# A four-layer transformer kernel: first rows by group without an opening barrier, and keys and values of the grouped-query layer made ahead

### What does this kernel compute?

```python
# layer 0
q = _ln(latents, sa_ln_g, sa_ln_b)
x = latents + _mha(q, q, sa_in_w, sa_in_b, sa_out_w, sa_out_b)
qc = _ln(x, ca_q_ln_g, ca_q_ln_b)
kv = _ln(tokens, ca_kv_ln_g, ca_kv_ln_b)
x = x + _mha(qc, kv, ca_in_w, ca_in_b, ca_out_w, ca_out_b)
return _fuse_moe(x, moe_ln_g, moe_ln_b, router_w, router_b, e_fc1_w, e_fc1_b, e_fc2_w, e_fc2_b)
...
# layer 2
h = _rmsnorm(hidden_states, ln1_w)
kv = _rmsnorm(kv_states, ln1_w)
q = (h @ Wq).reshape(bsz, q_len, NH, HD).transpose(0, 2, 1, 3)
k = (kv @ Wk).reshape(bsz, k_len, NKV, HD).transpose(0, 2, 1, 3)
v = (kv @ Wv).reshape(bsz, k_len, NKV, HD).transpose(0, 2, 1, 3)
...
q = _apply_rope(q, cos_q, sin_q)
k = _apply_rope(k, cos_k, sin_k)
...
hidden = residual + attn
residual = hidden
x = _rmsnorm(hidden, ln2_w)
x = jax.nn.silu(x @ Wgate) * (x @ Wup) @ Wdown
return residual + x
...
# layer 3
xn = layer_norm(x, ln_gamma, ln_beta)
q = xn @ bit_quant(Wq).T + bq
k = context @ bit_quant(Wk).T + bk
v = context @ bit_quant(Wv).T + bv
...
```

### Which lines change?

The rows of x are loaded group by group and the barrier after the opening is gone; engines wait for what they need. In both sixteen-head programs the first group is centred on VectorE, and in the second the context is turned and projected ahead of the rows. The router's sets are six instead of five with the last steps reordered, and three of its pairs are centred on VectorE. Before the expert stage only one weight is fetched ahead of the first rows, and the gates are made in that stage. Keys and values of nine context blocks are made at the end of the first sixteen-head program, written to main memory during the expert stage, and read back in the grouped-query layer; those of the other seven are made at the start of that layer.

```diff
+        wkv2 = view(l2w + 10240, [C, 2 * D])
...
+        EARLY = 9
+        LATER = B - EARLY
+        RING = 8
+        kv_kept = view(4096, [EARLY, 2 * D])
+        kv_in = view(0, [RING, 2 * D])
...
-        with nc.Block(no_gpsimd_drain=True) as block:
...
-
-        end_turn()
+        N_CONST = 9
+
+        def first_rows(sp):
+
+            for g in range(G):
+                sp.dma_start(xres[:, g * GB:(g + 1) * GB, :], A["x"].rearrange("b p d -> p b d")[:, g * GB:(g + 1) * GB, :])\
+                    .then_inc(ld_x[g], 16)
+                if g == 0:
+                    sp.dma_start(w_sa[:], A["w_sa"].rearrange("(c p) n -> p c n", p=P)).then_inc(ld["sa"], 16)
+
...
@@ -312,14 +327,16 @@
             for n, t in (("ca", w_ca), ("l1", w_l1), ("l3", w_l3)):
                 sp.dma_start(t[:], A["w_" + n].rearrange("(c p) n -> p c n", p=P)).then_inc(ld[n], 16)
 
+            sp.wait_ge(M["const"], N_CONST)
             for k in range(ZEROS):
                 sp.dma_start(xs_dram.rearrange("(p r) d -> p (r d)", p=P)[:, k * ZN:(k + 1) * ZN], zeros)\
                     .then_inc(ld["zeros"], 16)
+            sp.dma_start(wkv2, A["wkv2"].rearrange("(c p) n -> p c n", p=P)).then_inc(ld["wkv"], 16)
             sp.dma_start(down_bias, A["fc2b"]).then_inc(ld["fc2b"], 16)
...
@@ -571,7 +602,11 @@
                     in_b.append(("v0", g))
                     in_c.append(("v1", g))
                 if pair_out(t) is not None:
-                    in_c.append(("y", pair_out(t)))
+                    (in_c if router is None or t < LATE else in_b).append(("y", pair_out(t)))
+                if t >= LATE:
+                    turns = [("rx", q) for q in routed("turn", t)]
+                    results = [("re", t)] if has_results(t) else []
+                    in_c += results + turns if t < N + 1 else turns + results
                 if t == 1 and len(stages) > 1:
...
+                    def keys_values(n):
+                        if n == 0:
+                            pe.wait_ge(M["p_ok"], N)
+                            pe.wait_ge(M["wkv_ok"], C)
+                            turn_keys(0)
+                        if n + 1 < EARLY:
+                            turn_keys(n + 1)
+                        pe.wait_ge(M["cxT_ok"], n + 1)
+                        for k in range(2):
+                            for c in range(C):
+                                nc.tensor.matmul(S[n % 4][:, k * P:(k + 1) * P], wkv2[:, c, k * P:(k + 1) * P], ctx_turned[:, n % 2, c, :],
+                                                 start=(c == 0), stop=(c == C - 1))
+                        for c in range(C):
+                            ins = nc.tensor.matmul(S[n % 4][:, D:2 * D], ctx_turned[:, n % 2, c, :], wkv2[:, c, D:2 * D],
+                                                   start=(c == 0), stop=(c == C - 1))
+                        ins.then_inc(M["kv_full"], 1)
+
+                    def raw_group():
+                        turn_ctx("hc0", 0)
+                        turn_ctx("hc1", 0)
+                        await_moved(pe, ("hc0", 0))
+                        await_moved(pe, ("hc1", 0))
+                        project("k0", 0, D, cT_a)
+                        project("k1", 0, D + P, cT_a)
+                        turn("hx0", 0, x_rows, M["hx_ok"], GB)
+                        turn("hx1", 0, x_rows, M["hx_ok"], GB)
+                        values("v0", 0)
+                        values("v1", 0)
+                        await_moved(pe, ("hx0", 0))
+                        await_moved(pe, ("hx1", 0))
+                        project("q0", 0, 0, hT_a)
+                        project("q1", 0, P, hT_a)
+
+                    if first_program:
+                        pe.wait_ge(M["const"], N_CONST)
+                    if not raw_first:
...
                     for t in range(-5, END):
-                        g, phase = group_at(t)
+                        if raw_first and t == -5:
+                            raw_group()
+                            value_bias(0, banks[4], M["row_full"])
+                        g, phase = group_at(t) if t >= -1 or not raw_first else (NG, 0)
...
+                        if LATE <= t < N + 1:
+                            routed_results(t)
+                            routed_turns(t)
+                        if t >= N + 1:
+                            routed_turns(t)
+                            routed_results(t)
+                        for n in early_keys(t):
+                            keys_values(n)
                     if router is not None:
                         router.totals(pe, claim_home(pe, ("rt", 0))).then_inc(full(("rt", 0)), 1)
+                        for n in last_keys():
+                            keys_values(n)
...
                         router.act_gates(act)
+                        for n in last_keys():
+                            keys_values(n)
...
+                            if g == 0:
+                                pool.sem_inc(M["rstd_ok"], 1)
+                                continue
...
                     for t in range(END):
                         for q in routed("stats", t):
-                            router.centre(pool, link, q)
+                            if q < router.ON_VECTOR:
+                                router.centre(pool, nc.gpsimd, link, q)
+                            elif q + 1 < B // 2:
+                                router.late_rstd(pool, link, q)
+                        if router is not None and t + 1 == router.slots["stats"][-1]:
+                            router.late_rstd(pool, link, B // 2 - 1)
                         for k in routed_sets("place", t):
                             router.scatter(pool, k)
...
+                            if first_program:
+                                dve.wait_ge(ld["small"], 16 * 8)
+                                dve.wait_ge(M["const"], N_CONST)
...
+                            dve.wait_ge(M["rstd_ok"], 1)
+                            for j in range(GB):
+                                nc.vector.tensor_scalar(xn_a[:, j, :], xres[:, j, :], mv[:, 0, j, 0:1], rstd[:, 0, j:j + 1],
+                                                        ALU.subtract, ALU.mult).then_inc(M["hx_ok"], 1)
...
+                            if q >= router.ON_VECTOR:
+                                router.centre(dve, nc.vector, link, q)
+                        if t >= LATE:
+                            take_results(t)
...
+                        if router is not None and t == router.slots["logits"][-1]:
+                            router.shift(dve, link)
                     if router is not None:
                         router.block_tables(dve, link, await_job(dve, ("rt", 0)))
-                        router.dve_gates(dve, link)
...
             slots = {
                 "stats": [20, 22, 24, 26, 28, 30, 32, 34],
                 "turn": [23, 24, 25, 27, 29, 31, 33, 35],
-                "logits": [26, 26, 28, 28, 32, 32, 34, 36],
+                "logits": [26, 26, 28, 28, 30, 32, 34, 36],
             }
 
-            sets = [(0, 4), (4, 4), (8, 4), (12, 2), (14, 2)]
+            sets = [(0, 4), (4, 4), (8, 2), (10, 2), (12, 2), (14, 2)]
             set_slots = {
-                "rank": [26, 28, 32, 34, 36],
-                "choose": [27, 29, 32, 34, 36],
-                "count": [28, 30, 33, 35, 37],
-                "place": [28, 30, 33, 35, 37],
+                "rank": [26, 28, 30, 32, 34, 36],
+                "choose": [27, 29, 30, 32, 34, 36],
+                "count": [28, 30, 31, 33, 35, 37],
+                "place": [28, 30, 31, 33, 35, 37],
             }
+
+            ON_VECTOR = 5
+            keys_in = {}
...
             def first_loads(self, sp):
                 sp.wait_ge(M["tables"], 1)
-                for j in range(2):
-                    load_up(sp, j)
-                    load_down(sp, j)
+                load_up(sp, 0)
                 sp.wait_ge(M["tables"], 2)
                 sp.wait_ge(M["scattered"], 16 * 2 * B)
-                for j in range(2):
-                    load_rows(sp, j)
-
-            def dve_gates(self, dve, link):
+                load_rows(sp, 0)
+                load_rows(sp, 1)
+                load_up(sp, 1)
+
...
             def _(sp):
+                load_down(sp, 0)
+                load_down(sp, 1)
...
+            @block.gpsimd
+            def _(pool):
+                for n in range(EARLY):
+                    pool.wait_ge(M["y_ok"], 2 * n + 1)
+                    nc.gpsimd.dma_start(kv_dram[n], kv_kept[:, n, :]).then_inc(kv_stored, 16)
+                pool.wait_ge(kv_stored, 16 * EARLY)
+
...
+        def await_keys(eng, b):
+
+            if b < LATER:
+                eng.wait_ge(M["kv_moved"], b + 1)
+            else:
+                eng.wait_ge(ld_kv[b % RING], 16 * ((b - LATER) // RING + 1))
+
+        KEYS_BEFORE = {-3: [0, 1, 2], -2: [3, 4], -1: [5, 6]}
```

(97 more changed lines are left out.)

256 lines of the change are left out of this document (184 added, 72 removed).

### What does the profiler show before the change?

One profiled execution on the slowest core, in us unless ns is written; L12 is line 12 of the kernel. 1 busy time (PEld: TensorE's weight loads), 2 busy tenths in 40 slices (PEclk: granted clock), 3 DMA queues, 4 the chain that ended last, 5 costly groups with the idle time before them and its releaser, 6 DMA issues. The chain is left out here.

```text
span 1466.0 us, 34284 instructions
## 1 busy us (share of the span) xinstructions
PE 1292.3 (88%) x13938; PEld 1055.7 (72%) x13938; DVE 674.8 (46%) x1410; ACT 621.1 (42%) x1444; POOL 399.1 (27%) x517
## 2 busy tenths in 40 slices
PE   3899999983499999996888579999999999878997
PEld 1666666663489999995576468888888888655665
DVE  3577777774231000003373356455454453336666
ACT  1444545420244455552412036556455564324442
POOL 5224445156000000003630044334334242142200
PEclk9999999985699999997966789999999999889999
DMA  9900000011589999993700000000000000000000
GB/s 347 416 9 2 2 2 2 2 41 61 202 293 327 328 324 335 327 328 117 259 2 2 2 2 1 2 2 1 1 1 2 2 1 1 1 0 2 17 16 30
DMA packets 83325, 139.67 MB, mean 95 GB/s; under 512 B 5345, under 2 KB 63713, under 8 KB 83041
## 3 DMA queue, kind: packets, MB, share of 16 engines
q1 hardware_dynamic: 78816, 128.07, 24.9%
q0 software_dynamic: 3072, 8.39, 1.6%
q10 hardware_dynamic: 1280, 1.01, 0.2%
HBM read 108.36 MB, written 29.10 MB: 94 GB/s over the span
## 5 line engine op out<-in xcount | busy, mean ns | idle before, releaser
L1344 ACT ACTIVATE w_ca<-scores,fc1b 128x128 f32<-128x128 f32 x312 | 113.7, 367 | 139.5 <-PE scores L1300 119.5
L873 ACT ACTIVATE reg<-scores 128x1024 f32<-128x1024 f32 x96 | 93.0, 1021 | 145.7 <-PE scores L663 145.3
L1300 PEld LDWEIGHTS scores<-reg 128*128 128x128 f32 x1248 | 148.0, 195 | 4.6 <-issue 2.6
L1300 PE MATMUL scores<-reg 128*128 128x128 f32 x1248 | 148.5, 278 | 2.1 <-issue 1.1
L1310 PE MATMUL bank<-reg,w_ca 128*128 128x256 f32 x624 | 141.1, 380 | 0.3 <-DVE small L1358 0.3
L943 DVE TENSOR_REDUCE reg<-scores 128x8 f32<-128x1024 f32 x96 | 113.0, 1219 | 61.0 <-PE scores L653 61.0
L2042 ACT ACTIVATE reg<-reg,mx 128x128 f32<-128x128 f32 x256 | 99.2, 389 | 83.8 <-DVE mx L2222 83.5
L1367 DVE TENSOR_TENSOR reg<-bank,reg 128x256 f32<-128x256 f32 x39 | 16.6, 425 | 239.9 <-PE bank L1310 227.7
L1310 PEld LDWEIGHTS bank<-reg,w_ca 128*128 128x128 f32 x624 | 115.7, 190 | 14.3 <-DVE small L1358 0.3
L2131 POOL TENSOR_TENSOR reg<-reg,rden 128x512 f32<-128x512 f32 x64 | 66.5, 1040 | 210.8 <-DVE rden L2227 210.7
L1958 PE MATMUL scores<-reg 128*128 128x128 f32 x1024 | 122.4, 279 | 0.5 <-ACT reg L2065 0.5
(11 more groups left out here) (258 smaller groups left out, 2288.9 us busy)
## 6 DMA issues: line engine op xcount, KB each, us to landing
reg<-in_fc SPq DMA_DIRECT2D x78, 1024.0 KB, 7.6
expert_rows<-reg SPq DMA_DIRECT2D x36, 480.0 KB, 14.4
reg<-expert_rows SPq DMA_DIRECT2D x39, 128.0 KB, 6.1
expert_rows<-reg SPq DMA_DIRECT2D x39, 128.0 KB, 6.8
xres<-in_x SPq DMA_DIRECT2D x1, 2048.0 KB, 11.7
ctxr<-in_ctx SPq DMA_DIRECT2D x1, 2048.0 KB, 8.7
w_l<-in_w_l SPq DMA_DIRECT2D x2, 1024.0 KB, 12.3
out<-xres SPq DMA_DIRECT2D x8, 256.0 KB, 2.7
```

The lines of the kernel that those rows point to most:

```text
L873: ins = nc.scalar.activation(PT2[:, t % 2, 2 * half:2 * half + 2, :, :, :].rearrange("p r s c q -> p (r s c q)"), scores4[:, 2 * half:2 * ...
L1300: ins = nc.tensor.matmul(S[n % 4][:, 0:P], up_w8[j % 2][:, c, f * P:(f + 1) * P], xbT[:, j % 2, c, :], start=(c == 0), stop=(c == C - 1))
L1344: nc.scalar.activation(h1[:, j % 2, f, :], S[n % 4][:, 0:P], ACT.Gelu, bias=fc1b[:, bass.ds(e * FC + f, 1)]).then_inc(M["fc1_free"], 1)
```

### How fast was the old version?

| what | value |
|---|---|
| time, median of 3 (range) | 1470.95 us (1467.69 to 1471.15) |
| profiled execution: its time, its span | 1467.82 us, 1466.0 us |
| busy share of the span: PE, PEld, DVE, ACT, POOL | 88%, 72%, 46%, 42%, 27% |
| first work after the opening barrier | 13.56 us |
| last scatter issued in the first sixteen-head program | 369.44 us |
| first TensorE work of the expert stage | 384.11 us |
| first statistics and first scores of the grouped-query layer | 843.35 and 858.98 us |
| first statistics of the second sixteen-head program | 1296.39 us |

### What did the forecast say?

The prediction asked what keeps TensorE idle in four stretches and took TensorE as the grouped-query layer's bound. Savings of 5 (opening), 10 (routing's end), 16 (grouped-query) and 5 (last program) sum to 36 of 1470.95 us: 1435, range 1418 to 1456.

### What happened to the run time?

The edit cost 0.88% of the run time.

The changed kernel takes 1484.21 us (median of 7, 1481.97 to 1485.72); beside it the kernel before took 1471.05 us (median of 8). The ratio is 1.0088, with a 95% interval from 1.0077 to 1.01: 13 us slower, where 36 us faster had been forecast. The profiled execution took 1484.28 us and its span is 1482.5 us, 16.5 longer than the span before.

What follows compares the result with a forecast made beforehand.

Steps and rivals of the forecast that it cites:

- the opening: Kernel start: with four row blocks centred on VectorE, TensorE's turns start near 17 us instead of 22.25, 5 us less.
- routing's end: TensorE's idle 370 to 380 us before the expert stage: scatters and weight fetches rearranged, nine sets filling in, 10 us less.
- the grouped-query layer: TensorE-bound layer: 32 us less work in fifteen batches, against delays of about 9 and waits of perhaps 7; net 16 less.
- the last program: Second sixteen-head program, first scores 23 us after its start: turning the context while rows are centred saves 5 us.
- done meanwhile: Last program: the context's turning, which waited for centred rows, is done during that wait, saving 5 us.
- to fill a gap: Routing's end: nine key and value sets, about 2.4 us each, fill much of the time freed there; 10 us less remains.
- its way to end slower: Nine sets hold the barrier 15 us past today's start, grouped-query steps softmax-bound, seven sets cost 20: 1480 us; slower 0.05.
- earlier places and one weight instead of four: Routing's end: these, with shorter sets, should end TensorE's idle stretch some 15 us sooner.
- The waits opened by shorter filling work: Grouped-query layer, between softmax steps: shorter filling work opens waits of perhaps 7 us, counted against the gain.

### Why was the prediction wrong?

Four stretches were forecast to gain: the opening 5 us, routing's end 10, the grouped-query layer 16 and the last program 5. In the profiles the opening gained 5.2 and the grouped-query layer 6.4, but routing's end lost 14 and the last program 13.7.

**The main cause of the measured loss is where TensorE makes one small product.** The forecast for the last program was that turning the context "done meanwhile" saves 5 us. It followed the first scores and asked what they wait for, but not who else waits for TensorE in that order. In the new order the product of the value bias comes after all turns, keys, values and queries of the first group, at 1327.10 us. VectorE had to add that product to a row before anything else, and waited 19.38 us; GpSimd waited 25.90 us for VectorE; the second group's centring ended at 1337.78; TensorE then waited 7.90 us for it, and the first maxima came 10 us after their scores began. The program took 183.3 us instead of 169.6. Moving this product alone, up behind the turns of the context, brought the kernel from 1484.21 to 1470.9 us, against 1469.84 for the kernel before beside it (ratio 0.9999, 0.9983 to 1.0014). So the whole of the measured loss hangs on it. That the kernel without this fault only equals the one before, and is not 36 us faster, is the work of the other parts, the end of routing above all.

Part of the price was the clock. With the product late, TensorE was busy 5.87 of the first 10.8 us at a granted clock of 0.62 and 7.36 of the next 10 at 0.67, a mixture with more of the 1.2 than of the 2.4 GHz level; with it early the shares of the clock were 0.83 and 1.00. The first key projection took 3.75 us against 2.51. Over that whole program the same 2084 products kept TensorE busy for 150.4 us with the product late and 144.3 with it early, so by estimate some 6 of the 13.7 us are slower products and the rest is waiting. The Trainium skill, page "TensorE: Matmul & The Clock Gate", Part 1 on the clock gate, says that the throttled level is the default and that activity releases it. The rows agree in direction: with the product early TensorE worked from 1302.50 to 1306.85 without a gap, and from 1310 on the clock was 1.00. An early product alone does not bring that: the kernel before made it early too, waited 4.05 us for the centred rows behind it, and had 0.65 in its first 9.6 us.

That the context's turns ahead of the rows save time at all was wrong too. With the product early, the first scores still came 24.1 us after the program's start, against 23.3 before. With the old order put back and the centring on VectorE kept, they came 19.6 us after it, the kernel took 1466.87 us and its last program 165.9. So the wait for centred rows, out of which the 5 us were worked, goes away with the centring on VectorE alone, which gains 3.8 us in that program; with the context ahead, TensorE waits for ScalarE's copies between its products instead, twice 1.54 us.

**Routing's end was forecast 10 us shorter and came 14 longer** (the expert stage starts 8.9 us later, although the opening had gained 5.2). Three things had been missed, and part of the opening's gain was lost on the way.

The first is the preparation for the keys made ahead, which the forecast did not price at all. It stands in GpSimd's program ahead of the router's first centring. Timeline of the changed kernel, GpSimd, VectorE and TensorE:

```profile
240.08 3.96 POOL L1073 TENSOR_TENSOR ctx_rms<-ctx_rms,nhalf 128x4 f32<-128x4 f32 x4
...
244.03 3.11 POOL L1077 TENSOR_SCALAR reg<-reg,cols 128x512 f32<-128x512 f32 x2
...
247.23 0.19 POOL L1282 TENSOR_SCALAR small<-small 128x2 f32<-128x2 f32 x1
...
250.87 0.75 DVE L1274 BATCH_NORM_STATS2 small<-xres 128x6 f32<-128x256 f32 x2 [8.42 <-POOL reg L1295]
250.91 1.08 PE L1302 MATMUL bank<-ident,reg 128*128 128x128 f32 x4 [3.37 <-POOL reg L1295]
```

Four powers of 4 columns and two scalings take 7.1 us; the router's step begins at 247.23 instead of 241.23, VectorE waits 8.42 us (0.5 before) and TensorE 3.37 us for it. A kernel with the keys made ahead and the new order of the last program undone took 1464.76 us; with this preparation removed as well it took 1455.99, and its expert stage began at 374.9 instead of 386.3. Between the scores of two slots around the preparation lay 17.04 us with it and 7.82 without, so its price there was 9.2 us; the forecast had put it at nothing.

The second is that the nine sets were taken to fill a gap. They did fill it, but they also hold the barrier that ends the program. Timeline of the changed kernel:

```profile
388.57 0.60 ACT L962 ACTIVATE reg<-scores 128x512 f32<-128x512 f32 x1 [1.16 <-PE scores L786]
...
392.99 0.41 PE L1501 MATMUL bank<-ident,reg 128*128 128x128 f32 x2 [4.46 <-PEq L245]
```

The last copy of a set ends at 389.17, and the expert stage begins 3.8 us later, behind the barrier. The sets start at 367.57, while the rows that the expert stage needs are asked for from 378.45 on. With keys and values made in the steps again, and nothing else undone, that stage began at 385.94 instead of 392.99, 7 us sooner, and lasted 3.6 us less; with the sets it also writes them out. The prediction had this as its way to end slower, with the stage 15 us past its former start and a time of 1480 us; it began 8.9 past it. That 1480 lies near the measured 1484.21 is luck, since the last program's loss has no part in it.

The third is what earlier places and one weight instead of four bring: forecast at 15 us, they brought 3.6. With sets and preparation out of the way the last scatter was issued at 361.29 instead of 369.44, 8.15 us sooner, of which the opening in that profile gives 5.6, and the expert stage's first product came 13.6 us behind the scatter instead of 14.7. There the first rows were asked for from 367.88 on, and TensorE waited for the barrier until 374.86. The reciprocal root for the last centring, in the changed kernel, stands in GpSimd's program behind scatters and comes at 346.85, so VectorE waits 4.66 us there; what that alone costs was not tried.

On the way, 3.3 of the opening's 5.2 us were gone before the preparation began: the scores that came at 245.24 before came at 243.32, only 1.9 us sooner. In two windows of 20 us, 50 to 70 and 126 to 146, the granted clock was 0.91 with TensorE busy 18.26 and 17.91 us; in the same stretches of the kernel before (55.2 to 75.2 and 129.6 to 149.6) it was 1.00 with 18.26 and 17.95. Four products behind a wait took 3.01 us instead of 1.99. The profiles of all kernels with the preparation show these drops, those of the two without it do not; why is open.

These parts, 9.2, 7 and 3.3 less 3.6, come from different kernels; they add up to about 16 us, against the 14 measured.

**The grouped-query layer was forecast 16 us shorter and came 6.4 shorter.** The direction was right and three sizes were off. The forecast took 2.1 us of TensorE's work from each of fifteen steps. From the distance of the first block's scores to the last one's (387.8 us before, 371.3 after, for fifteen steps) and TensorE's busy share (102.16 of 103 us, then 95.92 of 99), a step's work fell from 25.64 to 23.98 us, by 1.66, which is 25 over fifteen steps instead of 32. The waits opened by shorter filling work were 0.56 us a step, 8.4 against the 7 allowed. The first scores came 26.0 us after the layer's start instead of 15.6, 10.4 against 9. That gives 25 − 8 − 10, about 6. Against the sets' price before and in the expert stage nothing is left: with the last program's order undone in both, the kernel took 1466.87 us with the sets made ahead and 1464.76 without, and with the new order in both 1484.21 and 1486.45; the intervals overlap both times.

**The opening was right:** 5.2 us, as forecast, by the first scores at 35.10 instead of 40.30; a block is centred in 0.35 us rather than the quarter that was taken.

The failed step as a whole was to price each part by the work and the waits of TensorE, and not to follow what VectorE and GpSimd, which work through their programs in order, find in front of them, nor which barrier a part holds.

### What carries over to other kernels?

When the order on the busiest engine changes, list for each of its products who waits for it and what stands behind that waiter in its own order; a product of 1 us issued 25 us later cost 13 here. Preparing data ahead is paid on an engine too: look what stands next in that engine's program, even if it is idle most of the span. Work put into a gap ahead of a barrier is free only up to the moment when the barrier would have opened.

### What did the runs show of the hardware?

A multiplication on VectorE with both inputs in on-chip memory stretched when GpSimd worked beside it. The lines of VectorE in the changed kernel's grouped-query steps (count, busy us and mean ns, idle):

```profile
L2512 DVE TENSOR_TENSOR w_l<-reg,rope 128x256 f32<-128x256 f32 x12 | 14.3, 1193 | 0.0
...
L2511 DVE TENSOR_TENSOR w_l<-reg,rope 128x256 f32<-128x256 f32 x12 | 4.7, 395 | 0.0
```

Both have the same shape, and both read the kept keys and a table from on-chip memory. The timeline shows the difference:

```profile
1033.95 0.40 DVE L2511 TENSOR_TENSOR w_l<-reg,rope 128x256 f32<-128x256 f32 x1
1034.12 1.13 POOL L2403 TENSOR_TENSOR reg<-reg,rden 128x512 f32<-128x512 f32 x1 [1.68 <-DVE rden L2496]
1034.26 1.26 DVE L2512 TENSOR_TENSOR w_l<-reg,rope 128x256 f32<-128x256 f32 x1
```

The first began before GpSimd's operation, the second inside it, and ended 0.27 us after it. It went so in 14 of the layer's 16 steps (1259 to 1493 ns). In the other two the second multiplication took 422 and 421 ns although it too began inside, and there GpSimd's operation took 1465 ns instead of 1131. So either the one engine or the other was held up, by what the durations show. Before the change the same multiplication read the keys from the accumulator bank and took 415 ns. So taking the keys from on-chip memory instead cost VectorE about 0.8 us in most steps. The Trainium skill, page "GPSIMD Engine Reference", section 1, Specifications, states that GpSimd's interface to on-chip memory is shared with VectorE and contended by VectorE instructions with two inputs there; these rows agree, with 1193 against 395 ns. Whether this causes the new waits in the steps was not tried.

The same work of TensorE ran at different clocks. From 50 to 70 us of the changed kernel and from 55.2 to 75.2 us of the one before TensorE was busy 18.26 of 20 us, with one wait of 1.69 us in both; the granted clock was 0.91 in the first, with a drop right behind the wait, and 1.00 in the second. No trace shows what makes the difference.
